# First experts: rows moved tile by tile through a table from slot to pair

**Trace summary.** One profiled execution on the slowest core, in us unless ns is written; L12 is line 12 of the kernel. 1 busy time (PEld: TensorE's weight loads), 2 busy tenths in 40 slices (PEclk: granted clock), 3 DMA queues, 4 the chain that ended last, 5 costly groups with the idle time before them and its releaser, 6 DMA issues. The chain is left out here.

```text
span 4638.8 us, 142149 instructions
## 1 busy us (share of the span) xinstructions
PE 3918.2 (84%) x64206; PEld 3075.8 (66%) x64206; DVE 2215.6 (48%) x4131; ACT 1766.8 (38%) x3676; POOL 680.3 (15%) x393
## 2 busy tenths in 40 slices
PE   7999998744995499999966889999963789999988
PEld 5777776533774288888734567777742668878865
DVE  4545554442443455555464355555525255555533
ACT  3444444210221244544422345445432244444431
POOL 1111110123002311111040011111103011111100
PEclk9999999766998699999987899999976899999988
DMA  2111210023996211111030111111013611111100
GB/s 81 52 62 65 65 56 28 17 76 103 343 350 226 85 39 39 39 40 44 12 92 20 31 51 39 44 38 38 31 27 114 210 60 39 39 39 39 33 10 32
DMA packets 109046, 330.32 MB, mean 71 GB/s; under 512 B 31680, under 2 KB 55760, under 8 KB 101632
## 3 DMA queue, kind: packets, MB, share of 16 engines
q1 hardware_dynamic: 98800, 299.61, 19.5%
q0 software_dynamic: 6912, 18.88, 1.3%
q10 hardware_dynamic: 2736, 2.75, 0.2%
HBM read 261.80 MB, written 51.00 MB: 67 GB/s over the span
## 5 line engine op out<-in xcount | busy, mean ns | idle before, releaser
L657 DVE TENSOR_REDUCE x_pm<-banks 128x4 f32<-128x1536 f32 (+2 forms) x512 | 935.4, 1827 | 694.1 <-PE banks L558 694.1
L759 ACT ACTIVATE x_pl<-banks 128x384 f32<-128x384 f32 x1536 | 628.8, 498 | 744.5 <-PE banks L541 744.4
L481 POOL TENSOR_TENSOR x_cl<-xnT,x_ch 128x1601 fp32r<-128x1601 f32 x116 | 386.3, 3330 | 2215.0 <-ACT x_ch L774 2215.0
L764 ACT ACTIVATE x_kT<-banks,x_bk 128x384 f32<-128x384 f32 (+2 forms) x512 | 305.1, 596 | 537.8 <-PE banks L569 537.8
L581 PE MATMUL banks<-x_wh,x_ch 128*128 128x256 f32 (+1 forms) x1664 | 490.8, 295 | 0.0
L541 PE MATMUL banks<-x_q,x_kT 32*128 32x128 f32 x13312 | 482.3, 277 | 4.3 <-issue 4.0
L558 PE MATMUL banks<-x_kT,x_q 32*128 32x384 f32 (+2 forms) x4096 | 459.0, 513 | 14.1 <-DVE x_v L689 9.0
L581 PE MATMUL banks<-x_wh,x_cl 128*128 128x256 f32 (+1 forms) x1664 | 469.0, 282 | 0.0
L581 PE MATMUL banks<-x_wl,x_ch 128*128 128x256 f32 (+1 forms) x1664 | 467.6, 281 | 0.0
L569 PE MATMUL banks<-x_ch,x_wh 128*128 128x384 f32 (+2 forms) x1024 | 410.8, 401 | 44.9 <-DVE x_cl L740 44.1
L541 PEld LDWEIGHTS banks<-x_q,x_kT 32*128 32x128 f32 x13312 | 436.6, 185 | 7.1 <-issue 4.5
(11 more groups left out here) (369 smaller groups left out, 5484.5 us busy)
## 6 DMA issues: line engine op xcount, KB each, us to landing
xnT<-in_ctxT SPq DMA_DIRECT2D x120, 800.5 KB, 4.4
e_w<-in_L_pack SPq DMA_DIRECT2D x127, 608.0 KB
e_w<-in_L_pack SPq DMA_DIRECT2D x21, 1154.0 KB
routed_x<-x_zero SPq DMA_DIRECT2D x16, 1024.0 KB, 9.1
e_xt<-routed_x SPq DMA_DIRECT2D x16, 1024.0 KB, 7.8
routed_y<-e_y SPq DMA_DIRECT2D x32, 512.0 KB, 7.5
a_swap<-a_raw SPq DMA_DIRECT2D x64, 128.0 KB, 2.3
actT<-in_ctxT SPq DMA_DIRECT2D x8, 800.5 KB, 4.3
```

The lines of the kernel that those rows point to most:

```text
L481: nc.gpsimd.tensor_tensor(cl[:, u, k, 0:CTX], staged(b, k), ch[:, u, k, 0:CTX], ALU.subtract).then_inc(low_done, 1)
L657: nc.vector.tensor_reduce(pm[:, c, :, g], src[:, :, 0:hi - lo], AX.X, ALU.max).then_inc(max_done, 1)
L759: nc.scalar.activation(probabilities(c, j, lo, hi).rearrange("p t q -> p (t q)"), mine[j][:, 0:(hi - lo) * P], ACT.Exp).then_inc(exp_done, 1)
L764: nc.scalar.activation(kT[:, c, lo:hi], mine[1 if g == 0 and inside(b if c else b - 1) else 0][:, 0:hi - lo], ACT.Identity, bias=col[:, c: ...
```

**Timings so far.**

- time, median of 3 runs: 4626.18 us (4622.71 to 4634.62)
- span of the profiled execution: 4638.8 us
- its mean granted TensorE clock: 0.915 of full speed
- busy PE, DVE, ACT, POOL: 84%, 48%, 38%, 15%
- HBM read, written: 261.80 MB, 51.00 MB
- packets of the GpSimd DMA queue: 6,912 with 18.88 MB
- first experts' stage: about 997 to 1548 us of the span

**Task.**

```python
def _mlp(x, gw, uw, dw):
    return jax.nn.silu(x @ gw.T) * (x @ uw.T) @ dw.T
x = hidden_states.reshape(B * S, H)
rw = _route(x, gate_w, gate_bias)                      # 1024 x 64, 8 nonzero in a row
expert_out = jax.vmap(lambda gw_, uw_, dw_: _mlp(x, gw_, uw_, dw_))(Wg, Wu, Wd)
routed = jnp.einsum('eth,te->th', expert_out, rw)
shared = _mlp(x, Sg, Su, Sd)
out = (routed + shared).reshape(B, S, H)
```

**Change tried.** Token rows now go once, in order, to `routed_x` (1,024 rows). VectorE makes two sets of ones for every token tile (which tile, which row), and TensorE multiplies them (64 matmuls in all) into a table of slot to pair, between the units of the shared expert. GpSimd then gathers the rows of each tile by an indirect DMA, and scatters each tile's results by another, to the row of its pair in `routed_y`; results of empty slots go to rows of their own behind those. So 254 indirect DMAs run within the 127 tiles, and none before or after. At the end SyncE reads `routed_y` back in order, one plain DMA of 1 MB for each token tile, and VectorE adds two token tiles in turns. The weights of the pairs are found within the tiles, one token tile every eighth tile. The zeros for `routed_x` in the first cross-attention are gone (a GpSimd memset, 16 DMAs of 1 MB).

```diff
@@ cross_attention @@
-                if clear is not None:
-                    for n in range(b * CLEARS // (B - 2), (b + 1) * CLEARS // (B - 2)):
-                        rows = clear[n * CLEAR_TILES * P:(n + 1) * CLEAR_TILES * P, :].rearrange("(p j) n -> p (j n)", p=P)
-                        sp.dma_start(rows, zero[:]).then_inc(net.cleared, 16)
@@ routed_experts, sync @@
+            sp.dma_start(x_rows.rearrange("(t p) n -> p t n", p=P), xn[:]).then_inc(rows_out, 16)
             sp.wait_ge(tiles_known, 1)
             for j in range(SLOTS):
                 load_weights(j)
-            sp.wait_ge(scattered, 16 * TILES * K)
-            for n in range(X_RING):
-                load_rows(n)
-            for j in range(ROUTED_TILES):
-                sp.wait_ge(y_ready, j + 1)
...
+            for j in range(SLOTS, ROUTED_TILES):
+                sp.wait_ge(down_done, SHARED + j - SLOTS + 1)
+                load_weights(j)
             for s in range(Y_RING):
+                sp.wait_ge(stored[s], 16 * uses(Y_RING, s))
+            for t in range(TILES):
+                if t >= BACK:
+                    sp.wait_ge(added, K * (t - BACK + 2 - t % 2))
+                rows = y_rows[t * P * K:(t + 1) * P * K, :].rearrange("(p k) n -> p (k n)", p=P)
+                sp.dma_start(yt[:, t % BACK].rearrange("p k n -> p (k n)"), rows).then_inc(back[t % BACK], 16)
@@ routed_experts, gpsimd @@
+            def gather(j):
+                s = j % X_RING
+                if j >= X_RING:
+                    pool.wait_ge(turned, j - X_RING + 1)
+                pool.indirect_dma_start(xt[:, s], None, x_rows, bass.IndirectOffsetOnAxis(ap=to_token[:, j:j + 1], axis=0)).then_inc(x_in[s], 16)
+            def scatter(j):
+                s = j % Y_RING
+                pool.wait_ge(y_ready, j + 1)
+                pool.indirect_dma_start(y_rows, bass.IndirectOffsetOnAxis(ap=to_pair[:, j:j + 1], axis=0), y[:, s],
+                                        None).then_inc(stored[s], 16)
+            nc.gpsimd.memset(xt[:], 0.0).then_inc(rows_out, 1)
+            pool.wait_ge(rows_out, 17)
+            pool.wait_ge(index_known, 1)
+            for j in range(X_RING):
+                gather(j)
+            for j in range(ROUTED_TILES):
+                if j + X_RING < ROUTED_TILES:
+                    gather(j + X_RING)
+                scatter(j)
@@ routed_experts, tensor @@
+            def index(t):
+                pe.wait_ge(ones_made, 2 * t + 2)
+                for k in range(K):
+                    last = nc.tensor.matmul(table, of_row[:, t % 2, k], of_tile[:, t % 2, k], start=(t == k == 0),
+                                            stop=(t == TILES - 1 and k == K - 1))
+                last.then_inc(ones_used, 1)
@@ routed_experts, vector @@
+            def ones(t):
+                if t >= 2:
+                    dve.wait_ge(ones_used, t - 1)
+                for k in range(K):
+                    n = t * K + k
+                    ins = nc.vector.tensor_scalar(of_tile[:, t % 2, k], pair[:, PAIRED:PAIRED + P], place[:, 0, n:n + 1], pair[:, n:n + 1],
+                                                  ALU.is_equal, ALU.mult)
+                ins.then_inc(ones_made, 1)
+                nc.vector.tensor_tensor(of_row[:, t % 2], spread(pair[:, PAIRED:PAIRED + P].unsqueeze(1), (P, K, P)),
+                                        spread(place[:, 1, t * K:(t + 1) * K].unsqueeze(2), (P, K, P)), ALU.is_equal).then_inc(ones_made, 1)
+            def index():
+                dve.wait_ge(ones_used, TILES)
+                link(nc.vector.scalar_tensor_tensor(spare[:], table, 0.0, pair[:, PAIRED + P:], ALU.is_equal, ALU.mult))
+                link(nc.vector.scalar_tensor_tensor(to_pair[:], table, -1.0, spare[:], ALU.add, ALU.add))
+                nc.vector.tensor_scalar(to_token[:], to_pair[:], 3, TOK - 1, ALU.logical_shift_right, ALU.bitwise_and).then_inc(index_known, 1)
...
             for n in range(TILES * K):
-                t, k = n // K, n % K
-                dve.wait_ge(back[n % RING], 16 * (n // RING + 1))
-                if k:
-                    dve.wait_ge(added, n)
+                t, k = 2 * (n // (2 * K)) + n % 2, n // 2 % K
+                if k == 0:
+                    dve.wait_ge(back[t % BACK], 16 * (t // BACK + 1))
+                else:
+                    dve.wait_ge(added, n - 1)
```

More of the change, by code:

```diff
@@ L71, in __init__ @@
         self.next_count = 0
-        self.cleared = nc.alloc_semaphore("cleared")
         whole = [ctx.enter_context(nc.psum_tensor(f"banks{i}", [P, 2048], F32)) for i in range(2)]
@@ L336, in _, with cross_attention @@
                                          scale=0.25, bias=scaled[:, 0:1]).then_inc(q_ready, 1)
-def cross_attention(net, tag, wk, bk, wv, bv, qT, m_rows, ahead, clear=None):
+def cross_attention(net, tag, wk, bk, wv, bv, qT, m_rows, ahead):
     nc, d = net.nc, net.dram
@@ L351, in cross_attention @@
     EARLY = GROUPS[0][1]
-    names = ("wv_in bias_in raw_in0 raw_in1 wk_high wk_low wv_high wv_low high_done low_done pad_set mask_in0 mask_in1 zero_set side_set shift_set "
+    names = ("wv_in bias_in raw_in0 raw_in1 wk_high wk_low wv_high wv_low high_done low_done pad_set mask_in0 mask_in1 side_set shift_set "
              "sums_set q_staged m_full max_done z_step z_ready z_turned nm_ready s_full exp_done k_full k_taken v_full "
@@ L356, in cross_attention @@
             block, wv_in, bias_in, raw_in0, raw_in1, wk_high, wk_low, wv_high, wv_low, high_done, low_done, pad_set, mask_in0, mask_in1,
-            zero_set, side_set, shift_set, sums_set, q_staged, m_full, max_done, z_step, z_ready, z_turned, nm_ready, s_full,
+            side_set, shift_set, sums_set, q_staged, m_full, max_done, z_step, z_ready, z_turned, nm_ready, s_full,
             exp_done, k_full, k_taken, v_full, v_taken, pv_full, o_taken, den_full, inverted, out_ready):
@@ L380, in cross_attention @@
         sets = [[net.bank(4 * n + j) for j in range(4)] for n in range(2)]
-        zero = net.sb(tag + "_zero", [P, CLEAR_TILES * D], ctx=mem) if clear is not None else None
         raw_v = early_p[:, 0].rearrange("p j t q -> p (j t q)")[:, 0:KC * D].rearrange("p (c f) -> p c f", c=KC)
@@ L462, in _ @@
             net.load_next(sp, *ahead)
-            if clear is not None:
-                sp.wait_ge(zero_set, 1)
             for b in range(B - 2):
@@ L484, in _ @@
                 nc.gpsimd.memset(side[:].bitcast(F32), 1.0).then_inc(side_set, 1)
-            if clear is not None:
-                nc.gpsimd.memset(zero[:], 0.0).then_inc(zero_set, 1)
             for u in range(2):
@@ L1400, in routed_experts @@
     SLOTS = 7
-    LOAD, X_RING = 8, 3
-    STORE, Y_RING = 4, 2
-    RING = 16
+    X_RING, Y_RING, BACK = 8, 8, 4
+    PAIRED = TILES * K
     SHARED = 2 * TILES
     UNITS = SHARED + ROUTED_TILES
-    LOADS = -(-ROUTED_TILES // LOAD)
-    STORES = -(-ROUTED_TILES // STORE)
-    names = ("const_in shared_in counted totals_ready chain owner_ready owner_turned tiles_known slots_known scattered "
+    names = ("const_in shared_in rows_out counted totals_ready chain owner_ready owner_turned tiles_known ones_made ones_used index_known "
              "gu_full silu_done h_ready turned xT_ready h_turned hT_ready down_done shared_added y_ready weighted added "
              + " ".join(f"w_in{s}" for s in range(SLOTS)) + " " + " ".join(f"x_in{s}" for s in range(X_RING)) + " "
-             + " ".join(f"stored{s}" for s in range(Y_RING)) + " " + " ".join(f"back{r}" for r in range(RING)))
+             + " ".join(f"stored{s}" for s in range(Y_RING)) + " " + " ".join(f"back{r}" for r in range(BACK)))
     with ExitStack() as mem, stage(nc, names) as (
-            block, const_in, shared_in, counted, totals_ready, chain, owner_ready, owner_turned, tiles_known, slots_known,
-            scattered, gu_full, silu_done, h_ready, turned, xT_ready, h_turned, hT_ready, down_done, shared_added, y_ready,
+            block, const_in, shared_in, rows_out, counted, totals_ready, chain, owner_ready, owner_turned, tiles_known, ones_made,
+            ones_used, index_known, gu_full, silu_done, h_ready, turned, xT_ready, h_turned, hT_ready, down_done, shared_added, y_ready,
             weighted, added, *sems):
@@ L1430, in routed_experts @@
         slot = net.sb(tag + "_slot", [P, TILES, K], ctx=mem)
-        spot_i = net.sb(tag + "_spoti", [P, 4, TILES * K], I32, ctx=mem)
-        slot_i = net.sb(tag + "_sloti", [P, TILES * K], I32, ctx=mem)
+        slot_i = net.sb(tag + "_sloti", [P, 3, PAIRED], I32, ctx=mem)
+        place = net.sb(tag + "_place", [P, 2, PAIRED], ctx=mem)
+        pair = net.sb(tag + "_pair", [P, PAIRED + 2 * P], ctx=mem)
+        of_tile = net.sb(tag + "_oftile", [P, 2, K, P], ctx=mem)
+        of_row = net.sb(tag + "_ofrow", [P, 2, K, P], ctx=mem)
+        to_pair = net.sb(tag + "_topair", [P, P], I32, ctx=mem)
+        spare = net.sb(tag + "_spare", [P, P], ctx=mem)
```

(86 more changed lines are left out.)

**Forecast.** The prediction took GpSimd to bound the stretches ahead of and behind the tiles, and TensorE the tiles, with GpSimd just beside it. Its terms summed as -44 + 10 - 43 = -77 us, giving 4550 us, range 4515 to 4720.

**Outcome.** Run time went down by 3.3%.

The kernel takes 4471.1 us (median of 4 runs, 4468.01 to 4477.33) against 4624.44 us of the kernel before (4 runs, 4619.7 to 4634.62): a ratio of 0.9672, 95% interval 0.9655 to 0.9689, or 153 us less.

What follows compares the result with a forecast made beforehand.

Steps and rivals of the forecast that it cites:

- The zeros of the cross-attention: In the first cross-attention, taking the zeros out was counted as nothing, since they wait for no one there.
- The tiles: In the experts' tiles, TensorE with GpSimd just beside it: 2.7 to 2.8 us per tile, a loss of 0 to 14, say 10 us.
- The scatters ahead of the tiles: Before the first tile, GpSimd's 64 scatters go and the 16 shared units end near 1075: about 44 us saved.
- The stretch behind the tiles: After the tiles, 86 us of 64 gathers at GpSimd's pace become about 43 us of loads and additions: 43 us saved.
- The rival: In the tiles, TensorE's crawl beside GpSimd's indirect DMAs follows: at 4 us a tile 165 us more, 4705 us; chance of slower 0.30.

**Why the prediction failed in two steps.**

The main cause of the 153 us is three serial stretches taken off the path: scatters ahead of the tiles, gathers behind them, and stops of TensorE under the zeros in the first cross-attention, 55, 52 and 47 us in the profiled executions. Put back one at a time, the scatters lengthened their stretch by 45.0 us, the gathers theirs by 54.7 us, and the zeros moved the stage's begin by 50.3 us. By their ratios of time they cost 48, 60 and 54 us, each good to about 12 us; that is 162 us together, so the three shares are known more roughly from the times than from the traces. A fourth stretch, the tiles, became 14 us shorter, of which 12 are the finding of the pairs' weights; this was read from the two traces and not tried alone. The forecast was 4550 us, 77 us less than before, with a range that began at 4515: the direction was right, and the size half of what was measured.

**The zeros of the cross-attention, counted as nothing "since they wait for no one there": this step failed.** No semaphore waits for them, but TensorE does: packets of instructions arrive over the same DMA engines, and behind the first MB of zeros one came some 4 us later than without. TensorE's idle time "issue" (idle with no semaphore to account for it) ahead of its value matmuls was 40.5 us with the zeros and 8.3 without, and the granted clock stood at 0.50 for 34.1 us with the zeros and for 3.4 without. With the zeros alone put back the kernel took 4530.0 us and the stops summed to 40.5 us again; with reads of the same size in their place, each behind the one before, it took 4503.2 us; with the same 16 MB in pieces of 128 KB, one in flight at a time, 4488.3 us. The row of "issue" waits could have been read ahead of time: a stage whose TensorE is "busy" at nine tenths, with unexplained stops of up to 3.5 us, is not one where a DMA is free.

The Trainium skill's page "Runtime: NRT & Kernel Launch", section "Instruction fetch mechanics", says that an engine's instructions are refilled in blocks of 16 KiB over a DMA queue of its own, and that this is mostly hidden. The trace agrees on the size (510 packets of the instruction queue with 8.36 MB in the kernel before, 16.4 KB each). By count it agrees on the hiding too, with 17 stops over 1 us behind some 90 packets of this stage, but these stops were up to 3.5 us long and came to most of the 40.5 us. The Trainium skill's page "DMA: Bandwidth & Descriptors", section "Queues, rings and completion order", says that a DMA engine takes turns between queues, but drains a whole packet of several descriptors from one queue first. That the pieces cost 8 us and the 1 MB DMAs 50 us fits it, but would fit plain service in order of arrival as well; no run here tells these apart or shows the descriptors themselves.

**The tiles, forecast at 2.7 to 2.8 us each, a loss of 10 us: this step failed too.** The 2.69 us that it started from was a mean over the stretch, and it held one stop that was 16 us longer than a tile and belongs to none, in which VectorE found all pairs' weights. The median pace was 2.49 us before and is 2.49 after, and the stretch became 14.4 us shorter. GpSimd's two indirect DMAs per tile, 2.52 us by the forecast, measured 2.56 us, so GpSimd is in truth the slower engine by 0.07 us a tile. It started ahead, with eight gathers before the first tile, and this lead had shrunk to 5.1 us at the 121st of 127 tiles; TensorE waited for rows only 1.6 us in all. That more tiles would have made GpSimd the limit follows from these figures, but was not tried.

**The scatters ahead of the tiles, forecast as a saving of 44 us, saved 55.** That GpSimd's scatters held the first tile up was right: with them alone put back, it came 45.0 us later. Mis-sized was the time of the shared expert's 16 units with the table among them, from their begin to the first tile: 65 us by the forecast (1010 to 1075), 53.0 us measured (963.67 to 1016.65). The kernel before lost more than the put-back scatters show, as its first tile waited longest for TensorE itself. The first rows were loaded by about 1107 us (the last load issued at 1098, median 8.9 us to landing). From 1112 to 1119 us no DMA ran, and TensorE worked without a gap on shared units left over from a crawl beside the scatters, in which its matmuls had been busy for 13.91 of 67 us from 1030 to 1097 us (stretch: us; busy PE, PEld, DVE, ACT, POOL; clock, DMA share, GB/s):

```profile
1112.00:1119.00 7.00, 7.00 (x33) 5.12 (x32) 2.06 (x6) 1.79 (x6) 0.00 (x0) 1.00 0.00 0
```

So about 12 us, from 1107 to 1118.99, went to the crawl's remains.

**The stretch behind the tiles, forecast as a saving of 43 us, saved 52.** The mechanism was right: with the gathers put back it took 92.7 us, against 38.0. The term was mis-sized at both ends. The old stretch was counted up to its last addition, 86 us, but the next stage began only 4 us later, 90 us behind the last copy. The new one was forecast at 43 us and took 38.0: the additions, now of two token tiles in turns, followed each other every 0.40 us (32 of them in 12.76 us) instead of every 0.48, so that 64 took about 26 us and not 31.

**The rival, that this crawl of TensorE beside GpSimd's indirect DMAs follows them into the tiles (4705 us), did not come.** In 310 us of tiles with 239 indirect DMAs TensorE was busy for 306.7 us. Even 64 scatters in a row beside the shared units, to neighbouring rows or to rows 8 KB apart, left it busy for 25.00 of 25 us. The crawl that the kernel before shows beside its scatters is real, but its cause was not found, and one stretch in which two things happened together was weak evidence for a rival with a chance of 0.30.

**What to carry to other kernels.**

A DMA that no one waits for is not free: look at TensorE's idle time without a releaser around each large one, and write background data in small pieces, one in flight at a time. Take a pace from the median distance between repeats, not from a stretch divided by its count, since the stretch may hold one stop that belongs to no repeat. Where a serial engine issues many small DMAs ahead of or behind a pipeline, its pace times their count is the price. Inside the pipeline the same issues cost almost nothing as long as the issuing engine keeps a lead: compare its pace with the pipeline's, and see how long the lead lasts.

**What the runs showed of the hardware.**

Writes of 1 MB of zeros behind a load of 800 KB were followed by stops of TensorE of 2.3 to 3.5 us at 12 of 14 places, with no semaphore involved; by the times of the packets, its instructions came late. A 1 MB read stopped it for up to 2.1 us, and writes of 128 KB at a time hardly more than nothing at all (11.2 against 8.3 us of stops in all). After one such stop of 2.6 us the granted clock was 0.50 for 6.8 us. GpSimd sustained two indirect DMAs of 128 rows of 1 KB per 2.56 us beside weight loads, at 343 GB/s and a DMA share of 0.96, while TensorE was busy for 306.7 of 310 us.
